# Three score buffers, one output bank and one misc bank in a fused state-space, attention and expert kernel

### What does this kernel compute?

```python
# u: (B=4, T=1024, 128); a scan over 256 states, then a block with attention and experts
def _L0_attn_ref(u, W_in, log_lambda, W_out, D):
    u_proj = einsum('btd,sd->bts', u, W_in)
    x_t = lam * x_{t-1} + (1 - lam) * u_proj_t          # scan over t
    return einsum('bts,ds->btd', xs, W_out) + u * D
def _L0_ffn_ref(x, ...):                                 # 16 query heads, 4 key heads, head size 8, 8 experts
    h = rmsnorm(x, ln1_w)
    q, k, v = h @ Wq + bq, h @ Wk + bk, h @ Wv + bv      # rope and rmsnorm per head on q and k
    out = softmax(causal(q @ k.T / sqrt(8))) @ v
    out = out * sigmoid(out @ Wg + bg)
    x = x + out @ Wo + bo
    h2 = rmsnorm(x, ln2_w)
    e = argmax(h2 @ Wr + br)                             # one expert for each token
    u1, u2 = split(h2 @ W1[e] + b1[e])
    return x + (u1 * sigmoid(u2)) @ W2[e] + b2[e]
x = layernorm(u + _L0_attn_ref(u, ...))
x = layernorm(x + _L0_ffn_ref(x, ...))
```

### What does the change do?

PSUM is divided anew: three score buffers of two banks (`S3`), one output bank (`O`) and one misc bank (`M[0]`). Both score pairs of a unit are issued ahead of the weigh of the unit before, where one stood ahead of it and one behind. Prologue and epilogue pieces use the banks of the score buffers as well as the misc bank (`places`). A step takes at most one piece that needs a bank, where it took two, and the piece qkv23 is planned later.

```diff
+SCORES = 3
+FREED = {0: 2, 1: 3}
+assert NU % PROBS == 0 and NO % 2 == 0
...
-AT_A = dict(up0=0, up1=1, z=11, x1T=34, qkv01=38, qkv23=39, qT=66, kT=68)
+AT_A = dict(up0=0, up1=1, z=11, x1T=34, qkv01=38, qkv23=44, qT=66, kT=68)
...
-AT_P1 = dict(qkv01=0, qkv23=1, qT=20, kT=21)
-AT_A0 = dict(up0=25, up1=26, z=34, x1T=50, qkv01=54, qkv23=55, qT=78, kT=80)
+AT_P1 = dict(qkv01=0, qkv23=3, qT=20, kT=21)
+AT_A0 = dict(up0=25, up1=26, z=34, x1T=50, qkv01=54, qkv23=58, qT=78, kT=80)
...
-        while u + 1 < NU and (start[u] < t or sum(n not in BANKLESS for _, n in steps[u]) >= 2
+        while u + 1 < NU and (start[u] < t or sum(n not in BANKLESS for _, n in steps[u]) >= 1
...
-N_FIRST = len(FILLS["before"])
+BANKS = 1 + 2 * SCORES
+
+
+def places():
+
+    used, found = [0] * BANKS, {}
+    for kind in ("before", "after"):
+        for piece, j in FILLS[kind].items():
+            bank = 1 + j % (BANKS - 1) if piece not in (("A1", "z"), ("A1", "x1T")) else 0
+            found[kind, piece] = bank, used[bank]
+            used[bank] += 1
+    return found
+
+
+PLACES = places()
+N_FIRST = sum(kind == "before" and bank == 0 for (kind, _), (bank, _) in PLACES.items())
...
-        if kind in ("before", "first"):
-            n = j + (N_FIRST if kind == "first" else 0)
-            where[name] = n % 2, n // 2
+        if kind in ("before", "after"):
+            where[name] = PLACES[kind, (r, name)]
+        elif kind == "first":
+            where[name] = 0, N_FIRST + j
         else:
-            j += N_OFF
-            if kind == "after":
-                j -= N_STEADY - len(FILLS["last"])
-            where[name] = j % 2, b * (N_STEADY // 2) + j // 2
+            where[name] = 0, b * N_STEADY + (N_OFF + j)
...
-        S2 = [ctx.enter_context(nc.psum_tensor(f"scores{i}", [P, 2, CH], F32)) for i in range(2)]
-        O = [ctx.enter_context(nc.psum_tensor(f"outputs{i}", [P, CH], F32)) for i in range(2)]
-        M = [ctx.enter_context(nc.psum_tensor(f"misc{i}", [P, CH], F32)) for i in range(2)]
-
-        PX, PU, PH, PY = M, [S2[0][:, i, :] for i in range(2)], [S2[1][:, i, :] for i in range(2)], O
+        S3 = [ctx.enter_context(nc.psum_tensor(f"scores{i}", [P, 2, CH], F32)) for i in range(SCORES)]
+        O = ctx.enter_context(nc.psum_tensor("outputs", [P, CH], F32))
+        M = [ctx.enter_context(nc.psum_tensor("misc", [P, CH], F32))] + [S3[i][:, h, :] for i in range(SCORES) for h in range(2)]
+
+        PU, PH, PX = [[S3[n][:, i, :] for i in range(2)] for n in range(SCORES)]
+        PY = [O, M[0]]
...
-                pool.wait_ge(scores_read, b * NS + UNITS[u]["subs"][-1] + 1 + 2)
+                pool.wait_ge(scores_read, b * NS + UNITS[u]["subs"][-1] + 1 + SCORES)
...
-            act.sem_inc(scores_read, 2)
+            act.sem_inc(scores_read, SCORES)
...
-                    nc.scalar.activation(dst, S2[n % 2][:, :, 0:w], ACT.Exp, scale=float(HD) ** -0.5).then_inc(scores_read, 1)
+                    nc.scalar.activation(dst, S3[n % SCORES][:, :, 0:w], ACT.Exp, scale=float(HD) ** -0.5).then_inc(scores_read, 1)
...
-            dve.sem_inc(o_read, 2)
+            dve.sem_inc(o_read, 1)
...
-                    v.transpose(oT[:, unit["g"], CH * unit["c"]:CH * unit["c"] + CH], O[unit["out"] % 2][:]).then_inc(o_read, 1)
+                    v.transpose(oT[:, unit["g"], CH * unit["c"]:CH * unit["c"] + CH], O[:]).then_inc(o_read, 1)
...
-                pe.wait_ge(scores_read, b * NS + n + 1)
+                pe.wait_ge(scores_read, b * NS + FREED.get(n, n + 1))
...
-                        ins = mm(S2[n % 2][:, m, at:at + w], kT[rows, g, P * i:P * i + P], qT[rows, pair, g, CH * (c + 1) - w:CH * (c + 1)],
+                        ins = mm(S3[n % SCORES][:, m, at:at + w], kT[rows, g, P * i:P * i + P], qT[rows, pair, g, CH * (c + 1) - w:CH * (c + 1)],
...
-                    pe.wait_ge(scores_read, b * NS + unit["subs"][-1] + 1 + 2)
+                    pe.wait_ge(scores_read, b * NS + unit["subs"][-1] + 1 + SCORES)
...
-                        ins = mm(O[unit["out"] % 2][32 * j:32 * j + 32, CH - w:CH], v_pad[:, i, g, :], probs[:, u % PROBS, j, at:at + w],
+                        ins = mm(O[32 * j:32 * j + 32, CH - w:CH], v_pad[:, i, g, :], probs[:, u % PROBS, j, at:at + w],
...
-                    for n in ahead[:1]:
+                    for n in ahead:
                         score(nb, n)
                     if u:
                         weigh(b, u - 1)
                     elif kind != "first":
                         weigh(b - 1, NU - 1)
-                    for n in ahead[1:]:
-                        score(nb, n)
...
+            for (kind, _), place in PLACES.items():
+                if kind == "before" and place[0]:
+                    read_bank(pe, place)
...
+            read_bank(pe, PLACES["after", ("C1", "rank")])
...
```

More of the change, by code:

```diff
@@ L96 @@
 PROBS = 4
-assert NU % PROBS == 0 and NS % 2 == 0 and NO % 2 == 0
+SCORES = 3
+FREED = {0: 2, 1: 3}
+assert NU % PROBS == 0 and NO % 2 == 0
 RUNS = {"A0": (1, 0), "A1": (1, 1), "C1": (-1, 1), "C0": (0, 0), "P1": (0, 1)}
 BANKLESS = ("norm", "gate", "scatter0", "scatter1", "scatter2", "scatter3")
-AT_A = dict(up0=0, up1=1, z=11, x1T=34, qkv01=38, qkv23=39, qT=66, kT=68)
+AT_A = dict(up0=0, up1=1, z=11, x1T=34, qkv01=38, qkv23=44, qT=66, kT=68)
 AT_C = dict(norm=5, gate=20, proj=40, h2T=83, logits=87, rank=96,
@@ L164 @@
 FILLS = {"before": number(PRO), "after": number(EPI), **{k: number(sum(v, [])) for k, v in PLANS.items()}}
-N_FIRST = len(FILLS["before"])
+BANKS = 1 + 2 * SCORES
[9 more added lines that the diff above has]
+N_FIRST = sum(kind == "before" and bank == 0 for (kind, _), (bank, _) in PLACES.items())
 N_STEADY = len(FILLS["steady"])
 N_OFF = N_FIRST + len(FILLS["first"]) - N_STEADY
-assert N_STEADY % 2 == 0
 def fillings(kind, b, run):
@@ L355, in block_kernel @@
         zeroed = sem("zeroed")
-        misc_full = [sem(f"misc_full{i}") for i in range(2)]
-        misc_read = [sem(f"misc_read{i}") for i in range(2)]
+        misc_full = [sem(f"misc_full{i}") for i in range(BANKS)]
+        misc_read = [sem(f"misc_read{i}") for i in range(BANKS)]
         scan_done = sem("scan_done")
@@ L811, in _ @@
             by_group = lambda ap: ap.rearrange("p (g d) -> p g d", d=HD)
-            v.tensor_tensor(b_vg, b_vg, by_group(O[0][:, KW:2 * KW]), ALU.add)
-            link(v.tensor_copy(w_vg, by_group(O[0][:, 0:KW])))
+            v.tensor_tensor(b_vg, b_vg, by_group(O[:, KW:2 * KW]), ALU.add)
+            link(v.tensor_copy(w_vg, by_group(O[:, 0:KW])))
             v.tensor_scalar(w_qkv[:], w_qkv[:], ln1_col[:], None, ALU.mult).then_inc(w_scaled, 1)
@@ L909, in stage_c @@
                 if name == "norm":
-                    dve.wait_ge(o_read, b * NO + NKV * (c + 1) + 2)
+                    dve.wait_ge(o_read, b * NO + NKV * (c + 1) + 1)
                     turned_o = oT[:, :, span].rearrange("p g (n x) -> p g n x", x=BLK)
@@ L1262, in _ @@
             pe.wait_ge(fold_loaded, 16)
-            mm(O[0][:, 0:KW], wv_t, wg_diag, start=True, stop=True)
-            mm(O[0][:, KW:2 * KW], bv_cols, wg_diag, start=True, stop=True).then_inc(folded, 1)
+            mm(O[:, 0:KW], wv_t, wg_diag, start=True, stop=True)
+            mm(O[:, KW:2 * KW], bv_cols, wg_diag, start=True, stop=True).then_inc(folded, 1)
             for run, name in PRO:
```

### What does the profiler show before the change?

One profiled execution on the slowest core, in us unless ns is written; L12 is line 12 of the kernel. 1 busy time (PEld: TensorE's weight loads), 2 busy tenths in 40 slices (PEclk: granted clock), 3 DMA queues, 4 the chain that ended last, 5 costly groups with the idle time before them and its releaser, 6 DMA issues.

```text
span 605.7 us, 11755 instructions
## 1 busy us (share of the span) xinstructions
PE 480.6 (79%) x3328; PEld 237.2 (39%) x3329; DVE 369.8 (61%) x1194; ACT 367.3 (61%) x504; POOL 187.9 (31%) x239
## 2 busy tenths in 40 slices
PE   5443698899989998989999898799995229999970
PEld 2332253244335444434433444234333216655540
DVE  8672755555957966785793887143144535767681
ACT  3402565777967896785798687689982214434330
POOL 3000311111264233236425124523315120243354
PEclk9765887899989999998999999799997559999995
DMA  3012123211032021113103102210103352233311
GB/s 104 18 39 94 43 74 135 68 68 44 28 128 74 36 77 39 60 55 107 65 2 97 42 26 69 102 49 2 36 1 112 131 160 65 79 85 87 92 52 35
DMA packets 25512, 40.57 MB, mean 67 GB/s; under 512 B 3896, under 2 KB 11768, under 8 KB 25472
## 3 DMA queue, kind: packets, MB, share of 16 engines
q1 hardware_dynamic: 21840, 32.17, 16.8%
q0 software_dynamic: 2816, 6.89, 3.2%
q10 hardware_dynamic: 816, 1.03, 0.5%
HBM read 24.47 MB, written 15.57 MB: 66 GB/s over the span
## 4 chain that ended last, share of the span: by engine, by line
PE 46%; DVE 11%; ACT 9%; issue 9%; POOL 3%; DMA 1%; POOLq 0%; ACTq 0%; DVEq 0%; SPq 0%
PE outputs L1243 13%; PE scores L1224 11%; ACT probs L695 7%; PE scores L1290 6%; PE outputs L1305 3%; PE misc L1139 2%; POOL xs_rows L580 2%; PE misc L1155 2%; PE misc L1167 2%; PE misc L1194 1%; PE scores L1291 1%; PE scores L1297 1%; PE misc L1184 1%; POOL probs L608 1%; ACT gate L683 1%
## 5 line engine op out<-in xcount | busy, mean ns | idle before, releaser
L695 ACT ACTIVATE probs<-scores 128x1024 f32<-128x1024 f32 (+1 forms) x320 | 285.8, 940 | 85.7 <-PE scores L1224 83.5
L1243 PE MATMUL outputs<-probs,v_pad 128*32 128x512 f32 (+3 forms) x1536 | 162.4, 512 | 6.7 <-POOL probs L608 6.6
L608 POOL TENSOR_SCALAR_AFFINE_SELECT probs<-probs 128x512 f32<-128x512 f32 x128 | 84.5, 674 | 257.0 <-ACT probs L695 256.8
L1224 PE MATMUL scores<-qT,kT 64*128 64x512 f32 (+3 forms) x768 | 148.4, 428 | 19.6 <-ACT probs L695 11.6
L1224 PEld LDWEIGHTS scores<-qT,kT 64*128 64x128 f32 x768 | 68.3, 190 | 165.3 <-ACT probs L695 109.2
L646 POOL DMA_INDIRECT out<-oT,number_out x40 | 38.8, 969 | 71.7 <-DVE oT L1083 62.5
L1243 PEld LDWEIGHTS outputs<-probs,v_pad 128*32 128x32 f32 x1536 | 34.4, 110 | 47.1 <-issue 26.5
L580 POOL DMA_INDIRECT xs_rows<-routed,slot x32 | 34.6, 1083 | 38.5 <-DVE slot L967 32.4
L1290 PE MATMUL scores<-probs,oT 128*128 x80 | 44.8, 642 | 1.4 <-ACT oT L745 1.0
L831 DVE TENSOR_TENSOR_SCAN stage<-lam,stage 128x512 f32<-128x512 f32 x16 | 21.4, 1373 | 31.4 <-ACT stage L667 28.8
L732 ACT ACTIVATE oT<-scores 128x256 f32<-128x256 f32 x40 | 15.3, 383 | 37.1 <-PE scores L1291 37.1
(11 more groups left out here) (177 smaller groups left out, 641.7 us busy)
## 6 DMA issues: line engine op xcount, KB each, us to landing
qT<-q_spill SPq DMA_DIRECT2D x128, 64.0 KB
stage<-xs_rows SPq DMA_DIRECT2D x42, 130.0 KB, 2.1
q_spill<-q_parts SPq DMA_DIRECT2D x16, 256.0 KB, 2.9
kT<-k_spill SPq DMA_DIRECT2D x64, 64.0 KB
stage<-in_uT SPq DMA_DIRECT2D x8, 256.0 KB, 4.8
k_spill<-k_parts SPq DMA_DIRECT2D x32, 64.0 KB
probs<-in_W SPq DMA_DIRECT2D x1, 2048.0 KB, 10.8
xs_rows<-zero_rows SPq DMA_DIRECT2D x1, 1300.0 KB, 12.2
```

Source lines behind the costliest of these rows:

```text
L608: nc.gpsimd.affine_select(out=pr, in_=pr, pattern=[[0, GH], [1, P]], compare_op=ALU.is_ge, fill=0.0, base=0, channel_multiplier=-1).then_i ...
L695: nc.scalar.activation(dst, S2[n % 2][:, :, 0:w], ACT.Exp, scale=float(HD) ** -0.5).then_inc(scores_read, 1)
L1224: ins = mm(S2[n % 2][:, m, at:at + w], kT[rows, g, P * i:P * i + P], qT[rows, pair, g, CH * (c + 1) - w:CH * (c + 1)], start=True, stop=Tr ...
L1243: ins = mm(O[unit["out"] % 2][32 * j:32 * j + 32, CH - w:CH], v_pad[:, i, g, :], probs[:, u % PROBS, j, at:at + w], start=unit["first"], s ...
```

### How long did it take before?

| | before |
|---|---|
| time, median of 3 runs | 606.56 us (605.88 to 608.53) |
| profiled execution, time | 607.45 us |
| profiled execution, span | 605.7 us |
| PE busy, 0 to 90 us | 50.91 us |
| PE busy, 200 to 300 us | 91.71 us, granted clock 0.98 |
| ACT busy, 200 to 300 us | 77.49 us |
| DVE busy, 200 to 300 us | 71.26 us |
| exponentials (L695), all | 285.8 us, mean 940 ns |
| weighs (L1243), all | 162.4 us |
| scores (L1224), all | 148.4 us |

### What was expected?

TensorE was taken to bound the attention stretch, lacking only a few short waits. From 606.6 us, 20.1 us of waits were subtracted and 46 us of output-bank stalls added: 632 us, range 603 to 655 us.

### Faster or slower?

Change in run time: +11.8%.

The kernel after takes 678.39 us (677.96 to 680.18) against 606.57 us: the ratio is 1.1176, with a 95% interval of 1.115 to 1.1203. The forecast was 632 us, in a range of 603 to 655 us. The direction was right, and the loss of 72 us is almost three times the 25 us forecast.

What follows compares the result with a forecast made beforehand.

Steps and rivals of the forecast that it cites:

- The stall: First weigh of a group waiting for VectorE's transpose out of the single output bank: 15.3 us a batch, 46 us over three.
- two late transposes of one batch: Transposes between groups ending after the next group's first weigh began in the old trace: 10.4 and 4.9 us of stall.
- the other six group ends of a batch: Remaining places in a batch where the output bank changes groups: taken as costing nothing.
- the way out: Later qkv23 and rotary chain let transposes slip ahead: stalls at a quarter, 11.5 us, kernel 598 us; chance of faster 0.15.
- The single misc bank: One misc bank for the pieces: taken as costing nothing.
- 20.1 us of waits: TensorE waits between 90 and 470 us, all removed: exponentials 10.4, masked probabilities 6.6, copy of x1T 3.1 us.

### Why the forecast had the right side and too small a size

**The main cause of the 72 us.** VectorE works through its pieces in order, and the change made TensorE wait for the end of its long chains. With one output bank, the first weigh of a group waits until the transpose behind those chains has emptied the bank: 17 waits, 76.6 us, the longest 11.38 us, against 0.2 us before. That one bank alone, put into the kernel before, made it 701.7 us in a single run, with 80.3 us of these waits. The Trainium skill, on the page "PSUM — Partial Sum Buffer", section "Summary: rules for kernel authors", has the general rule "Evacuate promptly", because the buffer is small. The trace shows what a late emptying costs here: the bank of the longest wait was full at 227.67 us, and its transpose began at 238.95 us.

**The stall was forecast rightly in kind, and its sum was mis-sized.** The forecast read two late transposes of one batch, 10.4 and 4.9 us, took the other six group ends of a batch as nothing, and came to 15.3 us in three batches, 46 us in all. The trace has 19.6 us in the first batch, 26.0 and 26.8 us in the two middle ones, and 4.2 us in the last. In the first middle batch the 10.4 us became 11.38 us, and the 4.9 us became nothing: that transpose now began at 270.74 us, ahead of the weigh at 274.49 us. But three of the group ends taken as nothing cost 3.96, 0.94 and 9.76 us. The two costly ones stood in the trace before, as a transpose that begins after the next group's first weigh:

```profile
191.09 1.06 PE L1243 MATMUL outputs<-probs,v_pad 128*32 128x512 f32 x8
193.71 0.68 DVE L982 STREAM_TRANSPOSE oT<-outputs 128x512 f32<-128x512 f32 x1
...
257.07 1.06 PE L1243 MATMUL outputs<-probs,v_pad 128*32 128x512 f32 x8
264.63 0.71 DVE L982 STREAM_TRANSPOSE oT<-outputs 128x512 f32<-128x512 f32 x1
```

and came in the trace after as

```profile
213.57 1.94 PE L1258 MATMUL outputs<-probs,v_pad 128*32 128x512 f32 x8 [3.96 <-DVE oT L997]
...
302.82 1.94 PE L1258 MATMUL outputs<-probs,v_pad 128*32 128x512 f32 x8 [9.76 <-DVE oT L997]
```

Taken at every group end of the trace before, the forecast's own measure (from the next group's first weigh to the end of the transpose) gives 84.7 us, 28.4 us of it in the first middle batch; the kernel with one output bank alone waited 80.3 us. With 84.7 in place of 46 the forecast's sum would be 671 us. That this comes near the 678 us measured is partly luck, since the terms below were still missing.

**The slower clock was left out.** A long wait does not end when the bank is free: the next weighs take 1.94 us instead of 1.06 us, at a granted clock of 0.72 over ten busy microseconds. With only the output bank changed, TensorE's busy time rose by 23.5 us for the same work, on top of 70.7 us of idle time. A second term of about a third of the first was missing from the sum. In the changed kernel it shows in the weighs, whose busy time rose from 162.4 to 180.1 us.

**A second loss was called the way out.** The forecast's other side was that the later qkv23 (the second half of the q, k and v projections) might let the transposes slip ahead of the long chains. At the place of the 4.9 us one did slip ahead, but the later qkv23 costs more than that. It falls behind proj, the projection of the attention's output, so that VectorE's rotary chain on q and k, which ends in `kn`, starts only after proj's chain; and the piece qT, in which TensorE transposes that chain's result, is not moved along. In the kernel before, that one number of the plan gave 642.4 us against 608.8 us. In the changed kernel most of this seems hidden, since TensorE already stands at the output bank while the rotary chain runs: the instruction that writes `kn` ran from 238.75 to 239.03 us, and the transpose began at 238.95 us. It came up as 48.5 us of waits for `kn` once ScalarE, in place of VectorE, emptied the bank, and the time was 649.2 us, not the 606.6 us of the kernel before. With two output banks and the old score order put back instead, and the rest of the change kept, there were 46.4 us of these waits and the time was 661.9 us.

**The single misc bank was taken as nothing, and it seems not quite nothing.** With proj behind qkv23 again, two output banks and the old score order, 10.2 us of waits were left in which qT cannot be issued until VectorE has read proj out of the only misc bank; that kernel took 630.4 us, against 661.9 us with proj ahead of qkv23. How its remaining 3.4% divides between this bank, one piece a step and the clock was not separated.

**The gain was real and of another make.** The forecast had 20.1 us of waits going, for score buffers, masked probabilities and x1T; 13.9 us went, of which 9.1 us at the score buffers (11.6 to 2.5 us). More came where the forecast had nothing: the scores' busy time fell from 148.4 to 127.6 us. Before, a full unit went from weigh to weigh in 1.83 us (204.80 to 206.63); after, in 1.66 us (390.47 to 392.13):

```profile
205.79 0.91 PE L1224 MATMUL scores<-qT,kT 64*128 64x512 f32 x4
206.63 1.07 PE L1243 MATMUL outputs<-probs,v_pad 128*32 128x512 f32 x8
...
390.47 1.06 PE L1258 MATMUL outputs<-probs,v_pad 128*32 128x512 f32 x8
391.47 0.73 PE L1239 MATMUL scores<-qT,kT 64*128 64x512 f32 x4
392.13 1.07 PE L1258 MATMUL outputs<-probs,v_pad 128*32 128x512 f32 x8
```

With two score buffers and the score order of before, beside a single misc bank and proj behind qkv23, the scores took 152.1 us, so none of this gain. Whether the order (both pairs of a unit issued together) or the third buffer brings it was not tried apart.

**Both repairs together.** With the bank copied out by ScalarE and proj moved behind qkv23, the kernel took 619.5 us. So taking VectorE's chains out of TensorE's way, at the output bank and at qT, gave back 59 of the 72 us. Moving proj alone, with VectorE still emptying the bank, was not run. What keeps the kernel 1.3% (0.5 to 2.2%) above the kernel before is open; a granted clock of 0.90 against 0.95 in the attention stretch and 12.7 us of waits at the misc bank are seen in its trace.

### What carries over to other kernels?

Before a buffer is given to another use, go through every place where its reader was late in the old trace, not a sample, and add them up: a second bank that shows no wait may be hiding several us at each of many places (84.7 us over the whole trace here, with two places of 10.4 us). Then add what TensorE loses in clock behind long pauses. When one chain of an in-order engine holds up two things, the trace shows only the wait that comes first, so moving a piece in the plan and freeing a bank have to be tried apart and together.

### What did the runs show of the hardware that was not expected?

Removing 76.6 us of waits by having ScalarE copy the output bank into SBUF gave back only 29 us. The two losses that cost 93 us (one output bank, in a single run) and 34 us (qkv23 planned later) when each was put alone into the kernel before were, in the change with its gain on the scores, 72 us together. ScalarE's 32 copies of the bank took 19.6 us, and its busy time rose by 15.9 us (359.5 to 375.4 us); they held up the weighs for only 0.4 us.
